# The start of a one-core recommender kernel: first ids loaded alone, both units filled in one go, late weights from SP

## The chip, the cores and the metric

One core of one Trainium2 chip. The metric is the time of one execution on the device, in microseconds; the median of three runs of the kernel before is 1348.38 us.

## The reference

39 embedding tables of 16 columns are read at 1024 x 39 ids. Three layers of a compressed interaction network follow (`_cin_layer`), each of them summed over the 16 columns, and a small tower of three matrix products on the sums and 16 dense features:

```python
e = jnp.stack([tbl_f[ids[:, f]] for f in 39 fields], axis=1)        # B x 39 x 16
for W, b in ((W0, b0), (W1, b1), (W2, b2)):                         # H = 128
    Xi = jnp.einsum('hjk,bjd,bkd->bhd', W.reshape(H, 39, Fi), e, Xi) + b[None, :, None]
    res.append(Xi.sum(axis=2))
h = jnp.concatenate([*res, dense_ctx], axis=1)                      # B x 400
h = relu(h @ W_top1 + b_top1); h = relu(h @ W_top2 + b_top2); y = h @ W_top3
```

The first layer has Xi = e; the reference is float32.

## The kernel before

The batch of 1024 is cut into 8 tiles of 128 examples, a tile into 16 steps i of 8 examples (128 columns: 8 examples x 16), two steps make a pair, four steps a quarter. Each engine walks over the same steps with a `body(t, first, last)` of its own, in an order written out by hand; semaphores join them.

**Embeddings.** POOL gathers rows of the tables with indirect DMAs (`gather(n)`, L438), 320 in all: the first 64 examples come in four units of 16 examples with 5 gathers each (20 gathers), the others in quarters of 32 examples with 10 each. POOL waits for `rows`, the sum of `ids` and `bases` that DVE makes for all 320 columns at once (L748). It does `AHEAD` = 23 gathers before its first step, and 4, 3, 3, 2, 3, 2, ... within the steps (`GATHERS`). SP writes a unit turned into DRAM (`write_turned`, L311), reads it back as `x_f` (L317) and, for all but the first two units, 18 times into `x_lay` (`read_lays`, L326), which takes SP some 8 us of issuing. `fetch_first` does this for the four units in order, `lay_out(t, q)` for the later quarters. The 8 small DMAs of `load_diagonal(t, q)` are issued by SP between them. Units 0 and 1 do not use `read_lays`: PE spreads `x_f` over 117 rows with `first_fill(m)` (L808; m = 0 to 2 is unit 0, m = 3 to 5 unit 1), and ACT (m = 0, 2, 3, 5) and DVE (m = 1, 4) copy the banks to `x_lay` (`first_copy`, L334).

**Layer 0.** DVE multiplies two parts of `x_lay` into `z` (`products(t, i)`, L665), PE sums `z` with `w0` into `cin0` for each pair (`layer0`, L820, seven parts of two passes), ACT and DVE make `x1_hi` and `x1_lo` from it (L478, L686). In a steady tile step i makes `products(t, i + ZLEAD)` with ZLEAD = 4; in tile 0 the dictionaries `PRODUCTS_FIRST` (behind the first `multiply_add` of a step) and `PRODUCTS_LATER` (at the step's end) give the products up to number 11. PE begins the layer 0 of pair i/2 + 1 in an even step i behind the fifth chunk; so step 2 wants products 4 and 5, step 4 products 6 and 7, step 6 products 8 and 9.

**Layer 1.** For each step PE makes ten chunks of four (once three) fields, each in three passes of high and low parts (`three_passes`, L829), five for ACT and five for DVE, in the order `ORDER`; those for DVE belong to the step before. ACT scales its five by `x_bd` into `scaled` (L497), POOL adds them up (L447), DVE multiplies and adds the other 19 fields onto the sum (`multiply_add`, L703) and makes `x2` (L711). PE turns that into `g` (`g_matmul`, L863), once a step, behind `layer0`'s first part where a step has both. `w1_hi` is cast by ACT in four parts (L614), `w1_lo` is subtracted by DVE in twenty (`w1_low`, L744): five, five and ten of them at three places.

**Layer 2 and the tower** of a tile run in steps 2 to 5 of the next tile. Their weights (w2, 2.5 MB, and 1.3 MB of the tower's) are loaded by ACT in step 3 of tile 0 (`load_late`, L598 to L607).

**The start.** SP issues ids, bases, ident, w0a, w0b, spread, mask, b0, b2 and b1 in this order; `s_const` counts six of them (ident, spread, mask, b0, b2, b1). ACT issues the four loads of W1 (2.5 MB) at once. PE waits for `s_const` and then multiplies `ident` by itself four times for each count n from `WARM_FROM` to `WARM_TO` - 1 of gathers issued (L988). Then come the fills of unit 0, layer 0 of pair 0 (which wants `products(0, 0)` and `(0, 1)` of DVE), the transposes for `x_bd`, the fills of unit 1, and the steps.

Of the kernel before, what the change touches and what calls it, by code (L numbers as in the profile page):

```python
# [29 lines left out]
P = 128  # L30
# [63 lines left out]
GQ = UNITS[-1].gathers  # L94
NDENSE, N1, N2 = 16, 512, 256
# [16 lines left out]
ZLEAD = 4  # L112
# [3 lines left out]
PRODUCTS_FIRST = {2: 5, 4: 7, 6: 9, 7: 11}  # L116
PRODUCTS_LATER = {1: 4, 3: 6, 5: 8, 6: 10}
# [5 lines left out]
WARM_FROM, WARM_TO, WARM_STEP = 3, 15, 4  # L123
AHEAD = 23
GATHERS = [4, 3] + [3, 2] * (TILES * GPT // 2 - 1)
# [41 lines left out]
def dlrm_cin_kernel(nc, tables, ids, bases, dense_t, w0a, w0b, b0, w1_t, b1, w2_t, b2,  # L167
                    wt1, bt1, wt2, bt2, wt3, identity, spreads, row_mask, turned, out):
    ctx = ExitStack()
    with ctx:  # L170
# [69 lines left out]
        first_banks = [y_dve[2], y_dve[0], y_dve[1], g_ps, y_dve[2], y_dve[0]]  # L240

        s_ids = sem("ids_loaded")
        s_rows = sem("rows_added")
# [104 lines left out]
        def _(sp):  # L348
            sp.dma_start(ids_sb[:, :], ids).then_inc(s_ids, 16)
            sp.dma_start(bases_sb[:, :], bases).then_inc(s_ids, 16)  # L350
            sp.dma_start(ident[:, :], identity).then_inc(s_const, 16)
            sp.dma_start(w0_two[:, 0], w0a).then_inc(s_w0, 16)
            sp.dma_start(w0_two[:, 1], w0b).then_inc(s_w0, 16)
            sp.dma_start(spread, spreads).then_inc(s_const, 16)
# [3 lines left out]
            sp.dma_start(parts[:, B1, :], bass.AP(b1.tensor, 0, [[0, P], [1, H]])).then_inc(s_const, 16)  # L358

# [112 lines left out]
        def _(act):  # L472
# [91 lines left out]
            def body(t, first, last):  # L564
                for i in range(GPT):
# [3 lines left out]
                    if first and i == 3:  # L569
                        load_late()  # L570
# [27 lines left out]
            def load_late():  # L598

                act.dma_start(w2[:, :, :], w2_t).then_inc(s_w2, 16)  # L600
                act.dma_start(wt1_z[:, :, :], wt1[0:3 * H, :].rearrange("(l p) n -> p l n", p=P)).then_inc(s_top, 16)
                act.dma_start(wt2_sb[:, :, :], wt2.rearrange("(l p) n -> p l n", p=P)).then_inc(s_top, 16)
                act.dma_start(wt3_sb[:, :], wt3).then_inc(s_top, 16)
                act.dma_start(bt1_sb[:, :], bt1).then_inc(s_top, 16)
                act.dma_start(bt2_sb[:, :], bt2).then_inc(s_top, 16)
                act.wait_ge(s_pad, 2)
                act.dma_start(wt1_dense[0:NDENSE, :], wt1[3 * H:3 * H + NDENSE, :]).then_inc(s_top, 16)  # L607

# [6 lines left out]

            for n in range(W1_LOADS):
                js = w1_js(n, W1_LOADS)
                cols = slice(js.start * H, js.stop * H)
                act.dma_start(w1_raw[:, cols], w1_t[:, cols]).then_inc(s_w1[n], 16)
# [9 lines left out]
            w1_high(3)  # L629
            act.wait_ge(s_const, 16 * 6)  # L630
            x1_high(0, 0)
            x_bd_copy(0, 0)
            for m in (3, 5):
                act.wait_ge(s_spread, m + 1)
                first_copy(nc.scalar.copy, m, s_first_act)
# [13 lines left out]
        def _(dve):  # L649
# [64 lines left out]
            def body(t, first, last):  # L714
                for i in range(GPT):
# [3 lines left out]
                    if first and i < 2 * ZLEAD:  # L719
# [27 lines left out]
            dve.wait_ge(s_ids, 32)  # L747
            nc.vector.tensor_tensor(rows[:, :], ids_sb[:, :], bases_sb[:, :], ALU.add).then_inc(s_rows, 1)  # L748
# [11 lines left out]
            for n in range(W1_EARLY):  # L760
                w1_low(n)
            dve.wait_ge(s_spread, 2)
            first_copy(nc.vector.tensor_copy, 1, s_first_dve)
            products(0, 0)
            products(0, 1)
            for n in range(W1_EARLY, W1_MIDDLE):
                w1_low(n)
            x1_low(0, 0)
            res0_sum(0, 0)
            dve.wait_ge(s_spread, 5)  # L770
            first_copy(nc.vector.tensor_copy, 4, s_first_dve)
# [12 lines left out]
        def _(pe):  # L784
# [62 lines left out]
            def dve_chunk(t, i, m):  # L847

                wait(pe, s_steps, t, GPT * STEPS, dve_steps(DC * i + DVE_FREE[m]))
                if t == 0 and i == 0:  # L850
                    pe.wait_ge(s_first_act, 4)
                    pe.wait_ge(s_first_dve, 2)
                    pe.wait_ge(s_w1lo, w1_pieces(dve_j(m)))
# [135 lines left out]
            pe.wait_ge(s_xf_first[0], 16)  # L989
            for m in range(FILLS // 2):  # L990
                first_fill(m)
# [5 lines left out]
            pe.wait_ge(s_first_act, 1)  # L997
            pe.wait_ge(s_first_dve, 1)
            for m in range(FILLS // 2, FILLS):
                first_fill(m)  # L1000
# [80 lines left out]
```

## Time and profile before

| what | value |
|---|---|
| three runs, median (lowest to highest) | 1348.38 us (1347.62 to 1351.68) |
| the profiled execution's own time | 1353.15 us |
| its span, first to last instruction | 1351.1 us |
| busy PE, DVE, POOL, ACT | 97%, 80%, 78%, 63% of the span |
| chain that ended last, by engine | PE 92%, DVE 3%, issue 1%, POOL 1%, DMA 1%, ACT's queue 1% |
| mean granted clock of TensorE | 0.989 |

The span is taken from one profiled execution; about 2 us lie around it. Times in a timeline are from the start of the span. A busy PE is not PE at its peak: its records overlap, and at the lower clock they are twice as long and still count as busy. "idle before" is the time that the engine stood still before an instruction, with what ended the wait.

### The profile page before, as it was taken

How to read it: one execution, taken by the hardware profiler on the slowest of the kernel's cores; microseconds unless marked ns; L12 is line 12 of the kernel's file. 1: busy time of each engine (PE TensorE's matmuls, PEld its weight loads, DVE VectorE, ACT ScalarE, POOL GpSimd, SP SyncE). 2: the span in 40 equal slices, each digit the busy share in tenths (PEclk: the TensorE clock that was granted, in tenths of full speed). 3: DMA queues.
4: the chain of work that ended last, by engine and by line, in shares of the span. 5: the costliest groups of instructions: out<-in, count | busy, mean ns of one | idle time of the engine just before them, and what ended most of it. 6: DMA issues, size and time to landing. Idle time of an engine off the chain costs nothing.

```text
span 1351.1 us, 22904 instructions
## 1 busy us (share of the span) xinstructions
PE 1307.2 (97%) x6280; PEld 1077.0 (80%) x6280; DVE 1077.1 (80%) x2846; ACT 856.6 (63%) x2873; POOL 1048.8 (78%) x836
## 2 busy tenths in 40 slices
PE   4868999999999999999999999999999999999998
PEld 4656888888888787888888888887888878888887
DVE  2756999589977999688996899868996789968884
ACT  1534777477756677567775677657775677756773
POOL 5656899589976899678996799868997789967662
PEclk9878999999999999999999999999999999999999
DMA  5251022222211222202222111222222022220100
GB/s 136 51 169 48 13 51 55 54 53 51 46 36 35 55 54 55 53 5 53 54 55 54 46 37 37 51 50 54 55 53 53 6 55 55 55 54 18 40 1 1
DMA packets 132485, 66.01 MB, mean 49 GB/s; under 512 B 100911, under 2 KB 108793, under 8 KB 132229
## 3 DMA queue, kind: packets, MB, share of 16 engines
q1 hardware_dynamic: 119477, 55.42, 16.2%
q0 software_dynamic: 10240, 2.64, 2.6%
q10 hardware_dynamic: 2640, 6.49, 1.4%
q8 instruction: 50, 0.82, 0.2%
q14 instruction: 78, 0.64, 0.2%
HBM read 57.78 MB, written 4.13 MB: 46 GB/s over the span
## 4 chain that ended last, share of the span: by engine, by line
PE 92%; DVE 3%; issue 1%; POOL 1%; DMA 1%; ACTq 1%; ACT 1%; SPq 0%; DVEq 0%; POOLq 0%
PE y_act L829 32%; PE y_dve L829 30%; PE cin L820 14%; PE misc L874 5%; PE g_ps L863 5%; DVE parts L703 2%; PE misc L886 1%; PE y_dve L988 1%; POOL parts L447 1%; PE misc L896 1%; DVE z L665 1%; PE misc L799 1%; DMA parts<-in_b 1%; DVE w_lo L744 1%; PE misc L888 0%
## 5 line engine op out<-in xcount | busy, mean ns | idle before, releaser
L497 ACT ACTIVATE scaled<-y_act,x_bd 128x128 f32<-128x128 f32 x2560 | 723.4, 373 | 426.7 <-PE y_act L829 400.5
L703 DVE SCALAR_TENSOR_TENSOR parts<-y_dve,x_bd,parts 128x128 f32<-128x128 f32 x2432 | 668.8, 340 | 218.4 <-PE y_dve L829 217.3
L447 POOL TENSOR_TENSOR parts<-parts,scaled 128x512 f32<-128x512 f32 x384 | 571.9, 1489 | 123.4 <-ACT scaled L497 103.5
L438 POOL DMA_INDIRECT emb<-in_tables,rows x320 | 308.8, 965 | 61.9 <-POOL parts L447 27.3
L829 PE MATMUL y_act<-w_hi,x_hi 128*128 128x512 f32 x640 | 325.4, 508 | 7.0 <-ACT scaled L497 7.0
L829 PE MATMUL y_dve<-w_hi,x_hi 128*128 128x512 f32 (+1 forms) x640 | 288.0, 450 | 1.9 <-DVE parts L703 1.9
L820 PE MATMUL cin<-z,w 117*128 117x256 f32 (+1 forms) x896 | 272.4, 387 | 13.5 <-DVE z L665 13.5
L829 PE MATMUL y_act<-w_hi,x_lo 128*128 128x512 f32 x640 | 253.0, 395 | 0.0
L829 PE MATMUL y_act<-w_lo,x_hi 128*128 128x512 f32 x640 | 251.9, 394 | 0.0
L829 PE MATMUL y_dve<-w_hi,x_lo 128*128 128x512 f32 (+1 forms) x640 | 245.4, 383 | 0.0
L829 PE MATMUL y_dve<-w_lo,x_hi 128*128 128x512 f32 (+1 forms) x640 | 244.7, 382 | 0.0
L447 POOL TENSOR_TENSOR parts<-scaled 128x512 f32<-128x512 f32 x128 | 167.8, 1311 | 92.3 <-issue 48.0
L820 PEld LDWEIGHTS cin<-z,w 117*128 117x128 f32 (+1 forms) x896 | 172.5, 194 | 49.2 <-DVE z L665 11.9
L665 DVE TENSOR_TENSOR z<-x_lay 117x1024 f32<-117x1024 f32 x128 | 208.0, 1626 | 1.6 <-ACT x_lay L334 1.6
L711 DVE TENSOR_REDUCE x<-parts 128x128 f32<-128x640 f32 x128 | 166.7, 1303 | 4.4
L829 PEld LDWEIGHTS y_act<-w_hi,x_hi 128*128 128x128 f32 x640 | 120.8, 189 | 41.5 <-ACT scaled L497 15.2
L829 PEld LDWEIGHTS y_dve<-w_hi,x_hi 128*128 128x128 f32 x640 | 120.9, 189 | 36.0 <-DVE parts L703 14.7
L829 PEld LDWEIGHTS y_act<-w_hi,x_lo 128*128 128x128 f32 x640 | 120.8, 189 | 27.3
L829 PEld LDWEIGHTS y_act<-w_lo,x_hi 128*128 128x128 f32 x640 | 121.7, 190 | 21.7 <-issue 0.6
L829 PEld LDWEIGHTS y_dve<-w_lo,x_hi 128*128 128x128 f32 x640 | 121.5, 190 | 21.7
L829 PEld LDWEIGHTS y_dve<-w_hi,x_lo 128*128 128x128 f32 x640 | 120.7, 189 | 21.7
L486 ACT COPY g_sb<-g_ps 128x320 f32<-128x320 f32 x128 | 96.4, 753 | 8.9 <-PE g_ps L863 8.9
(71 smaller groups left out, 620.7 us busy)
## 6 DMA issues: line engine op xcount, KB each, us to landing
x_lay<-turned SPq DMA_DIRECT2D x540, 78.0 KB
emb<-in_tables,rows POOLq DMA_INDIRECT x320, 2.5
x_diag<-x_bd SPq DMA_DIRECT2D x256, 9.8 KB
w<-in_w_t ACTq DMA_DIRECT2D x1, 2496.0 KB, 11.2
x_f<-turned SPq DMA_DIRECT2D x30, 78.0 KB
turned<-emb SPq DMA_DIRECT2D x30, 72.0 KB
g_sb<-in_w_t ACTq DMA_DIRECT2D x3, 640.0 KB, 7.8
turned<-emb SPq DMA_DIRECT2D x30, 48.0 KB
```

What stands on the lines that cost most here:

```text
L438: nc.gpsimd.indirect_dma_start(out=emb[:, q % RING, n % GQ * D:(n % GQ + 1) * D], out_offset=None, in_=tables, in_offset=bass.IndirectOffs ...
L447: nc.gpsimd.tensor_tensor(out_, a, b, ALU.add).then_inc(s_pool, 1)
L486: nc.scalar.copy(g_sb[:, :, GB * i:GB * i + GB].rearrange("k j b -> k b j"), g_ps[:, 0:GB * FJ].rearrange("k (b j) -> k b j", b=GB)).then_ ...
L497: ins = nc.scalar.activation(to[:, k * H:(k + 1) * H], y_act[(AC * i + m) % ACT_BANKS][:, k * H:(k + 1) * H], ACT.Copy, scale=x_bd[:, i, j ...
L665: nc.vector.tensor_tensor(to.rearrange("r (m n) c -> r m n c", m=NA), lay[:, 0:NA, :].unsqueeze(2).broadcast_to([KR, NA, NB, P]), lay[:, N ...
L703: nc.vector.scalar_tensor_tensor(out=acc, in0=bank[:, k * H:(k + 1) * H], scalar=x_bd[:, i, j:j + 1], in1=acc, op0=ALU.mult, op1=ALU.add). ...
L711: nc.vector.tensor_reduce(x2[:, i % 2, :], parts[:, first:first + JC + 1, :].rearrange("p s h -> p h s"), AX_X, ALU.add).then_inc(s_x2, 1)
L744: nc.vector.tensor_tensor(w1_lo[:, cols], w1_raw[:, cols], w1_hi[:, cols].bitcast(F32), ALU.subtract).then_inc(s_w1lo, 1)
L820: ins = nc.tensor.matmul(cin0, w0[0:rows, k, :], z[0:rows, pair % 2, k, :], start=(k == 0), stop=(k == KT - 1))
L829: ins = nc.tensor.matmul(bank[:, 0:hi - lo], x[:, i % 4 * P:(i % 4 + 1) * P], w[:, lo:hi], start=(p == 0), stop=(p == 2))
L863: nc.tensor.matmul(g_ps[:, 0:GB * FJ], x2[:, i % 2, :], x_diag[:, q % 2, i % QG, :, :], start=True, stop=True).then_inc(s_g, 1)
L874: ins = nc.tensor.matmul(misc[:, 0:P], w2[:, j, :], g_sb[:, j, :], start=(j == 0), stop=(j == F - 1))
```

## The change

The ids and bases of the first 20 gathers are loaded and added alone; the other 300 columns come last on SP's queue, and DVE adds them after five pieces of `w1_lo`. POOL waits for that sum before gather 20. ACT issues the loads of W1 only when the first ids have landed. On SP's queue `spread` and the small constants go ahead of w0a and w0b. PE fills from unit 0 and unit 1 one after the other, then does ten more products of `ident` (`WARM_MORE`), and only then layer 0 of pair 0; two of the fills go to the banks `y_act`. The warming before goes over seven counts instead of twelve. `load_late` is issued by SP after `lay_out(0, 3)` instead of by ACT in step 3. `AHEAD` is 24, and POOL does 3 gathers in step 0 instead of 4. In tile 0 the products 4 to 11 are made in steps 1 (4 and 5), 2 (6), 3 (7) and 4 to 7 (8 to 11), instead of steps 1, 2, 3, 4, 5, 6, 6 and 7. The copies of m = 3, 4 and 5 go ahead of the work on `x1`. Where the diff below has a line of "..." in the removed `load_late`, the lines are those that SP gets, with `act` for `sp`.

```diff
@@ -94,2 +94,3 @@
 GQ = UNITS[-1].gathers
+FIRST_GATHERS = UNITS[FIRST_UNITS].first
 NDENSE, N1, N2 = 16, 512, 256
@@ -115,4 +116,4 @@
 FILLS = NA + NB
-PRODUCTS_FIRST = {2: 5, 4: 7, 6: 9, 7: 11}
-PRODUCTS_LATER = {1: 4, 3: 6, 5: 8, 6: 10}
+PRODUCTS_FIRST = {1: 4, 3: 7}
+PRODUCTS_LATER = {1: 5, 2: 6}
 X_BD_PLACES = [13, 1, 6, 9]
@@ -122,5 +123,5 @@
 W1_EARLY, W1_MIDDLE = 5, 10
-WARM_FROM, WARM_TO, WARM_STEP = 3, 15, 4
-AHEAD = 23
-GATHERS = [4, 3] + [3, 2] * (TILES * GPT // 2 - 1)
+WARM_FROM, WARM_TO, WARM_STEP, WARM_MORE = 4, 11, 4, 10
+AHEAD = 24
+GATHERS = [3, 3] + [3, 2] * (TILES * GPT // 2 - 1)
 
@@ -239,5 +240,6 @@
         last_h2_banks = [g_ps, y_dve[0]]
-        first_banks = [y_dve[2], y_dve[0], y_dve[1], g_ps, y_dve[2], y_dve[0]]
+        first_banks = [y_dve[2], y_dve[0], y_dve[1], g_ps, y_act[1], y_act[0]]
 
         s_ids = sem("ids_loaded")
+        s_ids_first = sem("first_ids_loaded")
         s_rows = sem("rows_added")
@@ -348,8 +350,9 @@
         def _(sp):
-            sp.dma_start(ids_sb[:, :], ids).then_inc(s_ids, 16)
-            sp.dma_start(bases_sb[:, :], bases).then_inc(s_ids, 16)
+            def load_ids(gs, loaded):
+
+                sp.dma_start(ids_sb[:, gs], ids[:, gs]).then_inc(loaded, 16)
+                sp.dma_start(bases_sb[:, gs], bases[:, gs]).then_inc(loaded, 16)
+
+            load_ids(slice(0, FIRST_GATHERS), s_ids_first)
             sp.dma_start(ident[:, :], identity).then_inc(s_const, 16)
-            sp.dma_start(w0_two[:, 0], w0a).then_inc(s_w0, 16)
-            sp.dma_start(w0_two[:, 1], w0b).then_inc(s_w0, 16)
-            sp.dma_start(spread, spreads).then_inc(s_const, 16)
             sp.dma_start(mask[:, :], row_mask).then_inc(s_const, 16)
@@ -358,2 +361,6 @@
             sp.dma_start(parts[:, B1, :], bass.AP(b1.tensor, 0, [[0, P], [1, H]])).then_inc(s_const, 16)
+            sp.dma_start(spread, spreads).then_inc(s_const, 16)
+            sp.dma_start(w0_two[:, 0], w0a).then_inc(s_w0, 16)
+            sp.dma_start(w0_two[:, 1], w0b).then_inc(s_w0, 16)
+            load_ids(slice(FIRST_GATHERS, ALL_GATHERS), s_ids)
 
@@ -406,2 +413,13 @@
 
+            def load_late():
+
+                sp.dma_start(w2[:, :, :], w2_t).then_inc(s_w2, 16)
+                sp.dma_start(wt1_z[:, :, :], wt1[0:3 * H, :].rearrange("(l p) n -> p l n", p=P)).then_inc(s_top, 16)
+                sp.dma_start(wt2_sb[:, :, :], wt2.rearrange("(l p) n -> p l n", p=P)).then_inc(s_top, 16)
+                sp.dma_start(wt3_sb[:, :], wt3).then_inc(s_top, 16)
+                sp.dma_start(bt1_sb[:, :], bt1).then_inc(s_top, 16)
+                sp.dma_start(bt2_sb[:, :], bt2).then_inc(s_top, 16)
+                sp.wait_ge(s_pad, 2)
+                sp.dma_start(wt1_dense[0:NDENSE, :], wt1[3 * H:3 * H + NDENSE, :]).then_inc(s_top, 16)
+
             def body(t, first, last):
@@ -410,2 +428,4 @@
                 lay_out(t, 3)
+                if first:
+                    load_late()
                 if not first:
@@ -435,2 +455,4 @@
                 q = n // GQ
+                if n == FIRST_GATHERS:
+                    pool.wait_ge(s_rows, 2)
                 if n % GQ == 0 and q >= RING:
@@ -568,4 +590,2 @@
                         wait(act, s_xbd, t, QUARTERS, i // QG + 1)
-                    if first and i == 3:
-                        load_late()
                     for m in range(AC):
@@ -597,13 +617,2 @@
 
-            def load_late():
-
...
-
             def w1_high(n):
@@ -615,2 +624,3 @@
 
+            act.wait_ge(s_ids_first, 32)
             for n in range(W1_LOADS):
@@ -629,5 +639,2 @@
             w1_high(3)
-            act.wait_ge(s_const, 16 * 6)
-            x1_high(0, 0)
-            x_bd_copy(0, 0)
             for m in (3, 5):
@@ -635,2 +642,5 @@
                 first_copy(nc.scalar.copy, m, s_first_act)
+            act.wait_ge(s_const, 16 * 6)
+            x1_high(0, 0)
+            x_bd_copy(0, 0)
             act.wait_ge(s_w0sum, 1)
@@ -718,3 +728,3 @@
                         multiply_add(*before, 0)
-                    if first and i < 2 * ZLEAD:
+                    if first and i < ZLEAD:
                         if i in PRODUCTS_FIRST:
@@ -746,4 +756,8 @@
 
-            dve.wait_ge(s_ids, 32)
-            nc.vector.tensor_tensor(rows[:, :], ids_sb[:, :], bases_sb[:, :], ALU.add).then_inc(s_rows, 1)
+            def add_bases(gs):
+
+                nc.vector.tensor_tensor(rows[:, gs], ids_sb[:, gs], bases_sb[:, gs], ALU.add).then_inc(s_rows, 1)
+
+            dve.wait_ge(s_ids_first, 32)
+            add_bases(slice(0, FIRST_GATHERS))
             nc.vector.memset(wt1_dense[:, :], 0.0).then_inc(s_pad, 1)
@@ -761,2 +775,4 @@
                 w1_low(n)
+            dve.wait_ge(s_ids, 32)
+            add_bases(slice(FIRST_GATHERS, ALL_GATHERS))
             dve.wait_ge(s_spread, 2)
@@ -765,2 +781,4 @@
             products(0, 1)
+            dve.wait_ge(s_spread, 5)
+            first_copy(nc.vector.tensor_copy, 4, s_first_dve)
             for n in range(W1_EARLY, W1_MIDDLE):
@@ -769,4 +787,2 @@
             res0_sum(0, 0)
-            dve.wait_ge(s_spread, 5)
-            first_copy(nc.vector.tensor_copy, 4, s_first_dve)
             products(0, 2)
@@ -850,4 +866,2 @@
                 if t == 0 and i == 0:
-                    pe.wait_ge(s_first_act, 4)
-                    pe.wait_ge(s_first_dve, 2)
                     pe.wait_ge(s_w1lo, w1_pieces(dve_j(m)))
@@ -988,5 +1002,8 @@
                     nc.tensor.matmul(y_dve[1][:, 0:P], ident[:, :], ident[:, :], start=True, stop=True)
-            pe.wait_ge(s_xf_first[0], 16)
-            for m in range(FILLS // 2):
-                first_fill(m)
+            for half in range(2):
+                pe.wait_ge(s_xf_first[half], 16)
+                for m in range(half * FILLS // 2, (half + 1) * FILLS // 2):
+                    first_fill(m)
+            for k in range(WARM_MORE):
+                nc.tensor.matmul(misc[:, 0:P], ident[:, :], ident[:, :], start=True, stop=True)
             pe.wait_ge(s_w0sum, 1)
@@ -996,6 +1013,4 @@
             x_stage_two(0, 0)
-            pe.wait_ge(s_first_act, 1)
-            pe.wait_ge(s_first_dve, 1)
-            for m in range(FILLS // 2, FILLS):
-                first_fill(m)
+            pe.wait_ge(s_first_act, 4)
+            pe.wait_ge(s_first_dve, 2)
             tiles(pe, body)
```

## Rows read from the trace of the kernel before

**Rows 1.** Timeline of PE: start, us, what, [idle before it, and what ended it]

```profile
16.72 13.68 PE L988 MATMUL y_dve<-ident 128*128 128x128 f32 x96 [16.72 <-DMA parts<-in_b]
30.33 2.85 PE L808 MATMUL y_dve<-x_f,scaled 60*117 60x256 f32 x12
36.34 6.31 PE L820 MATMUL cin<-z,w 117*128 117x256 f32 x14 [3.16 <-DVE z L665]
...
45.72 0.50 PE L829 MATMUL y_act<-w_hi,x_hi 128*128 128x512 f32 x1
...
70.98 1.22 PE L820 MATMUL cin<-z,w 117*128 117x256 f32 x2 [5.18 <-DVE z L665]
...
89.40 0.79 PE L829 MATMUL y_act<-w_hi,x_hi 128*128 128x512 f32 x1 [6.32 <-ACT scaled L497]
...
103.21 0.70 PE L820 MATMUL cin<-z,w 117*128 117x256 f32 x2 [2.53 <-DVE z L665]
...
125.36 1.22 PE L820 MATMUL cin<-z,w 117*128 117x256 f32 x2 [2.58 <-DVE z L665]
...
146.79 0.60 PE L820 MATMUL cin<-z,w 117*128 117x256 f32 x2
...
165.09 0.60 PE L820 MATMUL cin<-z,w 117*128 117x256 f32 x2
```

**Rows 2.** Windows view: us; busy PE, PEld, DVE, ACT, POOL; granted clock, DMA share, GB/s

```profile
70.00:76.00 6.00, 5.02 (x11) 3.84 (x12) 1.96 (x5) 1.42 (x5) 3.20 (x3) 0.52 0.44 86
```

**Rows 3.** Timeline of DVE, the columns of rows 1

```profile
7.76 0.49 DVE L748 CUSTOM_DVE_ANT_0 rows<-ids_sb,bases_sb 128x640 uint16<-128x640 uint16 x1 [7.76 <-DMA bases_sb<-in_bases]
...
33.83 2.36 DVE L665 TENSOR_TENSOR z<-x_lay 117x1024 f32<-117x1024 f32 x2 [0.79 <-ACT x_lay L334]
...
43.26 0.48 DVE L686 SCALAR_TENSOR_TENSOR x_lo<-cin,b_sb,x_hi 128x256 fp32r<-128x256 f32 x1 [5.39 <-ACT x_hi L478]
...
48.72 9.82 DVE L744 TENSOR_TENSOR w_lo<-g_sb,w_hi 128x256 fp32r<-128x256 f32 x10
...
65.44 2.27 DVE L665 TENSOR_TENSOR z<-x_lay 117x1024 f32<-117x1024 f32 x1
...
183.72 1.62 DVE L665 TENSOR_TENSOR z<-x_lay 117x1024 f32<-117x1024 f32 x1
```

**Rows 4.** Timeline of the SP queue: start, us of issuing, what

```profile
17.20 0.39 SPq L311 DMA_DIRECT2D turned<-emb  x1
...
22.76 1.39 SPq L311 DMA_DIRECT2D turned<-emb  x3
25.61 0.33 SPq L317 DMA_DIRECT2D x_f<-turned  x1
...
43.49 7.39 SPq L326 DMA_DIRECT2D x_lay<-turned  x18
...
69.94 1.50 SPq L311 DMA_DIRECT2D turned<-emb  x3
```

**Rows 5.** Timeline of the ACT queue: the longest issue of `load_late`

```profile
80.64 4.89 ACTq L604 DMA_DIRECT2D bt_sb<-in_bt  x1
```

**Rows 6.** Timeline of POOL, the columns of rows 1

```profile
8.54 1.09 POOL L438 DMA_INDIRECT emb<-in_tables,rows  x1 [8.09 <-DVE rows L748]
...
20.38 0.94 POOL L438 DMA_INDIRECT emb<-in_tables,rows  x1 [0.30 <-issue]
...
49.06 1.55 POOL L447 TENSOR_TENSOR parts<-scaled 128x512 f32<-128x512 f32 x1 [10.39 <-ACT scaled L497]
```

**Rows 7.** DMA, us from issue to landing: three loads, then the gathers before 60 us

```profile
bases_sb<-in_bases SPq DMA_DIRECT2D x1, 160.0 KB, 6.5
...
x_f<-turned SPq DMA_DIRECT2D x1, 60.0 KB, 1.8
...
mask<-in_row_mask SPq DMA_DIRECT2D x1, 4.0 KB, 11.3
...
DMA to landing us min/median/max: 2.3/2.5/6.5
```

More of the change, by code:

```diff
@@ L596, in body @@
                             y_copy(t - 1)
-            def load_late():
[L600 to L607, printed above, removed]
             def w1_high(n):
@@ L629, in _ @@
             w1_high(3)
+            for m in (3, 5):
+                act.wait_ge(s_spread, m + 1)
+                first_copy(nc.scalar.copy, m, s_first_act)
             act.wait_ge(s_const, 16 * 6)
@@ L632, in _ @@
             x_bd_copy(0, 0)
-            for m in (3, 5):
-                act.wait_ge(s_spread, m + 1)
-                first_copy(nc.scalar.copy, m, s_first_act)
             act.wait_ge(s_w0sum, 1)
```

## The prediction

> **What bounds the kernel now.** The page gives PE 97% of the span and 92% of the chain that ended last, DVE 80%, POOL 78%. So only time at which PE stands, or runs slowly, can be won. I read PE's timeline for such places next [rows 1]. They all lie in the first tenth of the span. PE waits 16.72 us for the constants and then multiplies `ident` to 30.4; waits 3.16 for `z`; runs layer 0 of pair 0 slowly (14 passes of 256 columns in 6.31, 0.45 us each, where the 12 passes of unit 0's fills, as wide, took 2.85, 0.24 each); starts the steps at 45.72; and then stands 5.18 us before step 2's layer 0, 6.32 in step 3, 2.53 in step 4 and 2.58 in step 6. From step 8 (146.79) to step 10 (165.09) a pair takes 18.3 us, and I found no such wait there. The windows view adds the clock: in the 6 us behind the 5.18 of idle time the granted clock is 0.52, that is 1.2 GHz for nearly all of them [rows 2]. Last come the timelines of the engines that released PE [rows 3 to 6] and the landing times [rows 7].
>
> I compare two points of the kernel: the layer 0 of step 2 (70.98) and that of step 8 (146.79), 75.8 us apart where three free pairs would take 54.9. Behind step 8 I expect the old pace, so the whole change is the shift of step 8.
>
> **Ids alone.** The bases are the second load of SP. They took 6.5 us [rows 7] beside 2.5 MB of W1, so they left at 7.76 - 6.5 = 1.26 [rows 3]. Now they are small and ACT holds W1 back. The nearest price is `x_f`'s 1.8 us; the bounds are 1.8 and the old 6.5, and I take 1.8, as nothing else of size is on the queues. The sum then starts at 3.1 to 3.2 instead of 7.76, and the gathers at 3.9 instead of 8.54 [rows 6]: 4.6 us earlier. Unit 1 hangs on the tenth gather. It began at 20.38, SP wrote at 22.76, read `x_f` at 25.61 [rows 4], and that landed 1.8 later, at 27.4. All shifted by 4.6: 15.8, 18.2, 21.0, 22.8. The new wait of POOL before gather 20 falls at about 29; behind it are queued gathers and additions. The 300 other columns are last of some 4 MB that had all landed by 16.7 before [rows 1]; even with W1 2.6 us later that is 20, so the wait costs nothing. DVE's second addition costs at most the 0.49 of the first and lies before unit 0's copies. Holding W1 back delays `w1_hi` by the same 2.6 us; ACT had idle time there, and its last cast is wanted only by the late pieces of `w1_lo`.
>
> **Both fills in one go.** PE starts warming when `spread` and the small loads are in, by about 9, since w0 (0.8 MB) no longer stands ahead of them. Seven counts make 56 passes. The 96 of before took 13.68, 0.14 each; the last count waits for the tenth gather's issue at 16.7, so warming ends at about 17.5. The 12 passes of 2.85 us are the three fills of one unit. Unit 0's `x_f` lands by 19 (its write of 17.20 [rows 4], 2.6 to 4.6 earlier, plus 2.85 and 1.8), its fills end by 21.9; ACT and DVE copy, and `products(0, 0)` and `(0, 1)` take 2.36 [rows 3], so `z` is there by 25. Unit 1's fills run from 22.8 to 25.7. The ten more products are 20 passes: at 0.14 at most 2.9, at the pace of a warmed engine about 1.8; I take 1.8. Layer 0 runs from 27.5; at the fills' 0.24 its 14 passes take 3.4, to 30.9. The 3.16 of waiting and 2.9 of slow clock go, and so does the fill of unit 1 between layer 0 and the steps. `x1_lo` then starts at 31.5 instead of 43.26, and PE starts the steps at 32.0 instead of 45.72.
>
> **DVE is late next.** Before, it went from `x1_lo` over a copy and two products to ten pieces of `w1_lo` at 48.72, 5.5 us later. Now the copy is done already: 0.9 us for `x1_lo` and the sum, 2.4 for products 2 and 3, and the pieces start at 34.7. They took 9.82 for ten beside POOL's additions, which began 3.3 us after the steps [rows 6]; that relation stays, so I take 9.8 again, to 44.5. From there to the product at 65.44 it took 6.9 us (19 multiply-adds, the x1 work of a pair, `x2`). The change puts products 4 and 5 both in step 1. A product costs from 1.18 (half of 2.36) to 2.27; I take 1.62, as in a steady step. So product 5 ends at 44.5 + 6.9 + 3.2 = 54.6, and PE starts step 2's layer 0 there instead of at 70.98: **16.4 us won**. Bounds of the pieces and products: 2 less, 1.3 more. PE still idles a few us before this point, so I expect the low clock to follow as now, 6 x (1 - 0.52) = 2.9 us.
>
> **Steps 2 to 8.** Product 6 now ends step 2 and 7 is in step 3, 8 in step 4, 9 in step 5, each at least one step ahead of its use, so the waits of 2.53 and 2.58 and the slow stretches behind them go. ACT's step 3 has no loads ahead of it, so the 6.32 and its slow stretch go too. Three pairs at 18.3 and 2.9 of slow clock put step 8 at 54.6 + 54.9 + 2.9 = 112.4, where it was 146.79: **34.4 us won** in all. The cover of this: `x_lay` must be there. SP is ahead by 4.6, so unit 3's layouts are issued by 46.3 (50.9 before) and the first diagonal by 51.6; it is wanted at 54.6. Quarter 2 hangs on gather 30, the last of step 1 in both kernels; SP's write of 69.94 comes at about 55.5, its layouts are out by 68 and landed by 70, and product 8 wants them in step 4, at about 75.
>
> **Late weights on SP.** Seven issues: one took 4.89 on ACT [rows 5], the six others at least 0.46 each (1.39 for three) [rows 4]; 7.7 at least, 34 if all were like the longest; I take 10, near what ACT's step lost. They stand behind `lay_out(0, 3)`, which ends at about 103, and ahead of `dense`, the second diagonal of this tile's rest and tile 1's layouts. Mask, 4 KB, took 11.3 us behind 1 MB on the same queue and beside W1 [rows 7], so I let these 3.8 MB take 14. The diagonal, issued by 119 and landed by 121, is wanted at step 10, 130.7. That is cost nothing, with 10 us to spare; layouts of tile 1 come after that. The one gather fewer in step 0 and AHEAD's one more cancel.
>
> **Sum.** Profiled execution 1353.15 - 34.4 = 1318.7. The median shown is 4.8 below that execution; 1348.4 - 34.4 = **1314.0**.
>
> **Rivals.**
> (a) PE cools before layer 0. It idles about a us before and after unit 0's fills. For it: 3.16 of idle time was enough before. Against: each gap is shorter. Unit 1's fills and layer 0 would take twice their time, 5 more: 1319.
> (b) W1 takes the gathers' gain. The first gathers now run beside all of W1, and the slowest of before needed 6.5 us to land where 2.5 is the middle [rows 7]. If the tenth still lands with W1's end, the start moves 2 instead of 4.6: 1316.6. The Trainium skill, DMA: Bandwidth & Descriptors, "Queues, rings and completion order", says that a DMA engine takes its queues in turn, a packet from each; by that the gathers wait for W1's packets but not for its end. The 6.5 fits waiting and does not tell which.
> (c) DVE does not idle in step 1 and PE keeps its clock, or `w1_lo` is quicker: 3 to 5 less, 1310.
> (d) SP is the next bound: the queue with the late weights holds the diagonal or tile 1's layouts 20 us longer than I think (issues like the 4.89). 10 us spare are eaten, 10 lost, and a slow stretch: 1326.
> (e) Slower: POOL and DVE meet otherwise. A product takes 1.18 alone and 2.27 at 65.44, while POOL adds; 0.65 more than the 1.62 of a steady step [rows 3]. If the shift leaves the two at another phase, each of the 120 later steps could carry that. It decides only from the point at which DVE's work fills the step of 9.15 us; DVE is busy 80%, which speaks against it. With 0.34 of each 0.65 on the path, 120 x 0.34 = 41 us are lost against 34.4 won: 1355. The Trainium skill, SBUF — State Buffer, "Who interferes with whom", has a DVE instruction with two SBUF inputs contend with a GpSimd one that reads SBUF, so that one blocks the other; the rows of 1.18 and 2.27 agree. By that alone the phase could settle either way.
> (f) Ids do not come earlier and the warming is short: 4.6 + 3 lost, 1321.6.
>
> **Chances.** The forecast as it stands 0.50 (own range 1310 to 1318), (a) 0.16, (b) 0.11, (c) 0.08, (d) 0.05, (f) 0.04, (e) 0.03 and 0.03 for a gain given back to under 4 us elsewhere. The range leaves out (d), (e), the gain given back and the far part of (c), 0.15 in all: 1307 to 1323; the bounds of DVE's terms, 2 less and 1.3 more, lie within it. A measurement of this kernel can tell about 0.3%, 4 us. So faster 0.94, same 0.03, slower 0.03.
>
> **What would show it.** Right: first gather at 3.9, unit 1 filled by 26, layer 0 of pair 0 at 0.24 a pass and done by 31, step 2's layer 0 near 55, step 8's near 112, no idle time of PE in steps 3, 4 and 6, none for want of what stands behind the 7 loads on SP. Wrong: a granted clock of 0.5 around 28; a `cin` that waits for `z` in steps 4 to 8; a pair longer than 18.3 later on; `g_ps` that waits for `x_diag`.

## The result, and the profile after

The changed kernel took 1328.5 us, median of four runs (1327.35 to 1329.15), beside 1349.24 for the kernel before (four runs): a ratio of 0.984, with an interval of 0.983 to 0.986. It is faster by 20.7 us; forecast were 34.4, and a range of 1307 to 1323. The profiled execution took 1329.15 us (span 1327.4), 24.0 less than the profiled one of before, which lay 3.9 above its own median. So 24.0 stands against 34.4, and the other 3.3 of the median's miss are between executions.

PE's timeline of the changed kernel answers to [rows 1]; line numbers have moved (L988 is now L1002, L808 L824, L820 L836, L829 L845).

```profile
10.77 9.35 PE L1002 MATMUL y_dve<-ident 128*128 128x128 f32 x56 [10.77 <-DMA scaled<-in_spreads]
23.32 5.27 PE L824 MATMUL y_dve<-x_f,scaled 60*117 60x256 f32 x12 [3.21 <-DMA x_f<-turned]
28.39 1.91 PE L824 MATMUL g_ps<-x_f,scaled 60*117 60x256 f32 x4
30.10 3.62 PE L824 MATMUL y_act<-x_f,scaled 60*117 60x256 f32 x8
33.65 4.19 PE L1008 MATMUL misc<-ident 128*128 128x128 f32 x20
37.67 3.19 PE L836 MATMUL cin<-z,w 117*128 117x256 f32 x14
...
42.21 0.47 PE L845 MATMUL y_act<-w_hi,x_hi 128*128 128x512 f32 x1 [0.98 <-DVE x_lo L696]
...
59.92 0.44 PE L845 MATMUL y_dve<-w_hi,x_hi 128*128 128x384 f32 x1 [2.33 <-DVE parts L713]
...
65.95 0.70 PE L836 MATMUL cin<-z,w 117*128 117x256 f32 x2
...
121.07 0.60 PE L836 MATMUL cin<-z,w 117*128 117x256 f32 x2
```

The two points of the prediction are the last two rows: step 2's layer 0 at 65.95 (forecast 54.6, before 70.98) and step 8's at 121.07 (forecast 112.4, before 146.79). So 25.7 us were won at step 8, and about 1.7 of them are given back behind it. The waits for `z` in steps 2, 4 and 6 and the stall of step 3 are gone, as forecast; 20.7 of the 25.7 come from the 55.1 us between the two points, where before there were 75.8. Only 5.0 come from the start, where 16.4 were expected. The first two rows say why PE began late: warming ended at 20.1 (10.77 + 9.35), and `x_f` of unit 0 was there only at 23.32. What follows runs slowly: 12 passes of a fill in 5.27 where [rows 1] have 2.85. The windows view has the clock (columns as in [rows 2]):

```profile
24.00:26.00 2.00, 2.00 (x6) 1.46 (x6) 0.00 (x0) 0.59 (x1) 1.39 (x3) 0.50 0.24 40
28.00:30.00 2.00, 2.00 (x6) 1.56 (x5) 0.75 (x1) 1.37 (x2) 1.53 (x2) 0.50 0.39 77
38.00:40.00 2.00, 2.00 (x11) 1.76 (x10) 0.00 (x0) 0.00 (x0) 0.00 (x0) 1.00 0.15 39
```

The granted clock was 0.50 of 2.4 GHz from 24 on, and full again only at layer 0. SP's queue has what PE waited for. First a line of before, of the read of unit 0's `x_f`, which belongs to the 17.20 of [rows 4]; then the changed kernel:

```profile
19.46 0.34 SPq L317 DMA_DIRECT2D x_f<-turned  x1
```

```profile
16.16 0.38 SPq L313 DMA_DIRECT2D turned<-emb  x1
21.52 0.35 SPq L319 DMA_DIRECT2D x_f<-turned  x1
21.91 1.40 SPq L313 DMA_DIRECT2D turned<-emb  x3
24.69 0.33 SPq L319 DMA_DIRECT2D x_f<-turned  x1
```

Before, unit 0's write was issued at 17.20 and its read 2.26 us later. Now the write is issued only 1.0 earlier, though the first gather began 4.5 us earlier, and takes 5.36. The DMA view, of issues in this stretch, has `x_f` with 1.8 us as before, but the last of W1's four loads, issued at about 5.3, with 15.0. The last of SP's bulk loads, the other columns of the bases, landed at 20.8 (issued at 6.20, 14.6 us). Unit 1's write (21.91) stands directly behind unit 0's read on SP's queue, and itself took only 2.8. POOL and DVE, for [rows 6] and [rows 3]:

```profile
4.04 1.09 POOL L460 DMA_INDIRECT emb<-in_tables,rows  x1 [3.59 <-DVE rows L759]
...
45.53 3.51 POOL L469 TENSOR_TENSOR parts<-scaled 128x512 f32<-128x512 f32 x1 [10.30 <-ACT scaled L519]
```

```profile
41.47 0.48 DVE L696 SCALAR_TENSOR_TENSOR x_lo<-cin,b_sb,x_hi 128x256 fp32r<-128x256 f32 x1 [7.06 <-ACT x_hi L500]
...
44.47 3.44 DVE L754 TENSOR_TENSOR w_lo<-g_sb,w_hi 128x256 fp32r<-128x256 f32 x10
55.45 1.12 DVE L713 SCALAR_TENSOR_TENSOR parts<-y_dve,x_bd,parts 128x128 f32<-128x128 f32 x4 [7.54 <-POOL parts L469]
...
64.68 1.21 DVE L675 TENSOR_TENSOR z<-x_lay 117x1024 f32<-117x1024 f32 x1
```

The ten pieces of `w1_lo` took 3.44 instead of 9.82 us. Now it is POOL's first addition that is long: 3.51 where [rows 6] have 1.55. DVE's pieces began 1.06 us ahead of it; before, they were ahead too, by 0.34 (48.72 and 49.06). DVE then waited 7.54 us for POOL's fourth addition. The last line is product 5; it ended at 65.89, and PE began step 2's layer 0 at 65.95.

### The profile page after: what moved, and what is told of

Its sections match the earlier page's. It is cut to its first block, busy times and chain, and to the rows that moved or that the text cites. A ratio compares the mean times of both kernels' runs of the same rounds, so it can differ in the third digit from the quotient of the medians.

```text
span 1327.4 us, 22862 instructions
## 1 busy us (share of the span) xinstructions
PE 1301.9 (98%) x6260; PEld 1073.7 (81%) x6260; DVE 1072.3 (81%) x2847; ACT 858.5 (65%) x2873; POOL 1050.8 (79%) x836
## 3 DMA queue, kind: packets, MB, share of 16 engines
q1 hardware_dynamic: 121301, 59.32, 17.5%
## 4 chain that ended last, share of the span: by engine, by line
PE 92%; DVE 3%; POOL 2%; issue 2%; DMA 1%; ACT 0%; ACTq 0%; SPq 0%; POOLq 0%; DVEq 0%
PE y_act L845 32%; PE y_dve L845 30%; PE cin L836 14%; PE misc L888 5%; PE g_ps L877 5%; DVE parts L713 2%; PE misc L900 1%; POOL parts L469 1%; PE misc L910 1%; PE misc L815 1%; POOL emb L460 1%; DMA emb<-in_tables,rows 1%; PE misc L902 0%; PE y_dve L824 0%; DMA turned<-emb 0%
## 5 line engine op out<-in xcount | busy, mean ns | idle before, releaser
L845 PE MATMUL y_act<-w_hi,x_hi 128*128 128x512 f32 x640 | 323.7, 506 | 1.7 <-DVE x_lo L696 1.0
L845 PE MATMUL y_dve<-w_hi,x_hi 128*128 128x512 f32 (+1 forms) x640 | 287.2, 449 | 5.0 <-DVE parts L713 5.0
L836 PE MATMUL cin<-z,w 117*128 117x256 f32 (+1 forms) x896 | 265.9, 379 | 0.1
L845 PE MATMUL y_act<-w_hi,x_lo 128*128 128x512 f32 x640 | 252.4, 394 | 0.0
L845 PE MATMUL y_act<-w_lo,x_hi 128*128 128x512 f32 x640 | 250.9, 392 | 0.0
L845 PE MATMUL y_dve<-w_hi,x_lo 128*128 128x512 f32 (+1 forms) x640 | 244.6, 382 | 0.0
L845 PE MATMUL y_dve<-w_lo,x_hi 128*128 128x512 f32 (+1 forms) x640 | 244.0, 381 | 0.0
L836 PEld LDWEIGHTS cin<-z,w 117*128 117x128 f32 (+1 forms) x896 | 168.7, 189 | 33.2 <-DVE z L675 0.5
L845 PEld LDWEIGHTS y_dve<-w_hi,x_hi 128*128 128x128 f32 x640 | 120.4, 188 | 40.0 <-DVE parts L713 19.0
L845 PEld LDWEIGHTS y_act<-w_hi,x_hi 128*128 128x128 f32 x640 | 120.4, 188 | 35.2 <-ACT scaled L519 8.6
L845 PEld LDWEIGHTS y_act<-w_hi,x_lo 128*128 128x128 f32 x640 | 120.2, 188 | 27.2
L845 PEld LDWEIGHTS y_act<-w_lo,x_hi 128*128 128x128 f32 x640 | 121.3, 190 | 21.6
L845 PEld LDWEIGHTS y_dve<-w_lo,x_hi 128*128 128x128 f32 x640 | 121.1, 189 | 21.3
L845 PEld LDWEIGHTS y_dve<-w_hi,x_lo 128*128 128x128 f32 x640 | 120.3, 188 | 21.6
```

Of the source, the lines that this page charges most:

```text
L836: ins = nc.tensor.matmul(cin0, w0[0:rows, k, :], z[0:rows, pair % 2, k, :], start=(k == 0), stop=(k == KT - 1))
L845: ins = nc.tensor.matmul(bank[:, 0:hi - lo], x[:, i % 4 * P:(i % 4 + 1) * P], w[:, lo:hi], start=(p == 0), stop=(p == 2))
```

## Experiments

Each edit is against the changed kernel. Two marks are compared with the times: step 2's and step 8's layer 0 in the profiled execution. Run 13 below is the changed kernel once more, and its step 2 comes 6.6 us earlier than in the profile above. So a difference of a few microseconds in the first mark is not shown to be the edit's unless the trace has the row that makes it.

A third mark parts the start from the rest: `x1_lo` (41.47 above). From it to step 2's layer 0 it took 24.5 us in the changed kernel and in runs 1 to 5 and 7, and 22.3 in runs 6, 9, 10 and 11. From step 2 to step 8 it took 55.1 in all of these but run 7. Run 13 has 25.4 and 54.2, which together are the same 79.6 within 0.1. So nearly all that the runs 1 to 5 differ by lies ahead of `x1_lo`, where one program's executions differ too.

**1. The bytes ahead of unit 0**

```diff
-            sp.dma_start(w0_two[:, 0], w0a).then_inc(s_w0, 16)
-            sp.dma_start(w0_two[:, 1], w0b).then_inc(s_w0, 16)
-            load_ids(slice(FIRST_GATHERS, ALL_GATHERS), s_ids)
...
                 fetch_first(unit)
+                if unit == 0:
+                    sp.dma_start(w0_two[:, 0], w0a).then_inc(s_w0, 16)
+                    sp.dma_start(w0_two[:, 1], w0b).then_inc(s_w0, 16)
+                    load_ids(slice(FIRST_GATHERS, ALL_GATHERS), s_ids)
```

> Edit against the changed kernel: w0a, w0b and the other 300 columns of ids and bases (1.1 MB) are issued by SP behind unit 0's read of x_f instead of ahead of unit 0's write. Theory 1 (the 1.1 MB on SP's own queue hold unit 0's gathers and its write, which took 5.4 us instead of 2.3): unit 0's x_f read is issued at 19 or before instead of 21.52, PE never idles over 1.5 us before the fills, the six fills take under 7 us instead of 10.3, and step 2's layer 0 comes at 60 to 62 instead of 65.95; 1324. Theory 2 (W1, 2.5 MB, on ACT's queue ahead of ACT's two writes holds them): the read stays within 1 us of 21.5 and the time within 2 us of 1328.5.

1326.57 us (1323.74 to 1327.32). SP's queue:

```profile
14.91 0.39 SPq L313 DMA_DIRECT2D turned<-emb  x1
17.19 0.34 SPq L319 DMA_DIRECT2D x_f<-turned  x1
...
19.28 1.56 SPq L313 DMA_DIRECT2D turned<-emb  x3
25.02 0.34 SPq L319 DMA_DIRECT2D x_f<-turned  x1
```

Unit 0's write takes 2.28 again and its read is 4.3 us earlier: the first theory, as far as unit 0 goes. But unit 1's write, now behind the moved 1.1 MB, takes 5.7, and its read comes no earlier than in the changed kernel. PE fills unit 0 at full clock, then idles 2.96, and the granted clock is 0.50 from 28 on. Step 2's layer 0 comes at 63.63, short of the 60 to 62 expected.

**2. W1 behind unit 0**

```diff
             act.wait_ge(s_ids_first, 32)
+            load_w1(range(1))
             w1_high(0)
...
                 write_turned(act, 0, which)
-            w1_high(1)
+            load_w1(range(1, W1_LOADS))
             for m in (0, 2):
...
+            w1_high(1)
```

(`load_w1(ns)` is the old loop over the loads, for the numbers given.)

> Edit: of the four loads of W1 only the first (0.58 MB) is issued when the first ids have landed; the other three (1.9 MB) go behind ACT's two writes of unit 0, and w1_high(1) goes behind the copies of m = 0 and 2. Theory (what stands on the 16 DMA engines beside and ahead of unit 0 sets the start; gathers, writes and loads share them): unit 0's gathers land by 13 instead of 16.16, its write takes 2.3 to 3 instead of 5.4, SP's read of x_f comes at 16 to 17 instead of 21.52; unit 1's read at 21 to 23 instead of 24.69; step 2's layer 0 at 62 to 64. Rival (the bytes are only moved: unit 1's gathers and write now stand beside them): unit 0 earlier, unit 1's read at 24.5 or later, and step 2's layer 0 within 1 us of 65.95.

1329.07 us (1328.56 to 1329.85), step 2's layer 0 at 66.80: the rival. Its gathers landed by 14.8 and its read was issued at 17.10, but the read itself, the same 60 KB, took 7.1 us beside the three loads of W1 on another queue. The DMA view of 17.0 to 17.5 us:

```profile
g_sb<-in_w_t ACTq DMA_DIRECT2D x1, 640.0 KB, 7.2
x_f<-turned SPq DMA_DIRECT2D x1, 60.0 KB, 7.1
```

So its own queue did not protect this small transfer. The Trainium skill, DMA: Bandwidth & Descriptors, "Queues, rings and completion order", has each DMA engine take turns between the queues. No row here shows the turns; the read landed at 24.2, together with the last of W1's loads (the first line), so it was not out before the bulk. Whichever way the 4 MB were laid, unit 1 came no earlier: its reads were issued at 24.69, 25.02 and 24.91 in the changed kernel and these two. The way to it differs. In runs 1 and 2 unit 1's write was issued at 19.28 and 17.82 and itself took 5.7 and 7.1 us beside the moved bytes; in the changed kernel it took 2.8, but stood behind unit 0 on SP's queue.

**3. W1 at once**

```diff
-            act.wait_ge(s_ids_first, 32)
```

> Edit: ACT issues the loads of W1 at once again, without waiting for the first ids. Theory (bytes bound the start: all of the 4 MB must pass before unit 0 is out, so holding W1 back only moves its end): first gather 0.5 to 2 us later, unit 0's x_f read 1.5 to 2.5 us earlier than 21.52, time 1 to 4 us less. Rival (holding W1 back is what gives the gathers their 4.5 us): first gather at 6 to 8, unit 0's read at 22 or later, time 1 to 4 us more.

1322.26 us (1320.96 to 1324.38), step 2's layer 0 at 62.96. Neither theory as written: the gain is larger than the first said, and `x_f` gained less. PE's timeline:

```profile
14.38 8.14 PE L1001 MATMUL y_dve<-ident 128*128 128x128 f32 x56 [14.38 <-DMA scaled<-in_spreads]
22.83 2.85 PE L823 MATMUL y_dve<-x_f,scaled 60*117 60x256 f32 x12 [0.31 <-DMA x_f<-turned]
```

The gathers began at 7.15 instead of 4.04 (the rival's figure), and still unit 0's read was issued at 21.01 instead of 21.52, unit 1's at 24.39. Unit 0's write was issued only at 18.74, just as the last bulk load landed (18.9), and took 2.27. Three microseconds of earlier gathers are worth nothing at `x_f`: they wait for the bytes. The gain in this profile is mostly another one. The constants landed later, so warming ended at 22.5, close to the fills, and unit 0's fills ran at full clock. From the first fill to the end of layer 0 it took 15.0 us, where the changed kernel took 17.5.

**4. Longer warming**

```diff
-WARM_FROM, WARM_TO, WARM_STEP, WARM_MORE = 4, 11, 4, 10
+WARM_FROM, WARM_TO, WARM_STEP, WARM_MORE = 4, 15, 4, 10
```

> Edit: WARM_TO 15 instead of 11, so PE multiplies ident until gather 14 is issued (about 21.5). Theory (the 3.2 us of idle time before unit 0's fills drop the clock, and fills, ident products and layer 0 pay for it): granted clock 1.00 from 22 to 36, fills of a unit in 2.85 us instead of 5.3, layer 0 of pair 0 done by 35 instead of 40.8, the whole 5 to 6 us less: 1323. Rival (x_f and z arrive so late that the clock is not on the path): layer 0 done at 39 to 41, no more than 1 us less.

1326.21 us (1323.7 to 1327.0), step 2's layer 0 at 65.55. Neither theory as written: unit 0's fills took 2.85, but then PE idled 1.37 us for unit 1, the clock fell at about 31, the ten products took 4.63 and layer 0 was done at 40.4. Unit 1 was late here by itself: its read was issued at 26.89, 2.2 us later than in the changed kernel, since the write ahead of it took 4.5 instead of 2.8. So this run closed the first gap and opened a second, and what the first alone is worth it does not show.

**5. No products behind the fills**

```diff
-WARM_FROM, WARM_TO, WARM_STEP, WARM_MORE = 4, 11, 4, 10
+WARM_FROM, WARM_TO, WARM_STEP, WARM_MORE = 4, 11, 4, 0
```

> Edit: WARM_MORE 0 instead of 10, so nothing stands between unit 1's fills and layer 0 of pair 0. z and w0 are there by 31.6, the fills end at 33.65. Theory (the ten products take 4.2 us on the path and give back 3.1 by layer 0 at the full clock): layer 0 runs at 0.45 a pass from 33.7 to 40, x1_lo within 1 us of 41.47, the time within 1 us of 1328.5. Rival (they warm nothing that matters): layer 0 done by 37.5, 3 us less. Rival (without them the clock stays low into the steps): 2 us more.

1324.98 us with a wide spread (1317.61 to 1328.43). In the profiled execution layer 0 took 6.11 from 34.16, `x1_lo` came at 40.87 (41.47 with the products), step 2's layer 0 at 65.36. The first theory: what they cost they give back, to 0.6 us in these profiles.

**6. All of w1_lo early**

```diff
-W1_EARLY, W1_MIDDLE = 5, 10
+W1_EARLY, W1_MIDDLE = 5, 20
```

> Edit: W1_MIDDLE 20 instead of 10, so DVE makes all twenty pieces of w1_lo in its idle time before x1_lo. Theory (DVE's ten late pieces block POOL's first addition, which took 3.51 us instead of 1.55, and POOL's fourth addition ends DVE's wait of 7.5 us): first addition 1.3 to 1.6 us, DVE's first multiply-add 2 us earlier (53.4), step 2's layer 0 at 64 instead of 65.95, 2 us less in all. Rival (POOL's late start hangs on ACT and on its gathers, not on DVE): the additions end as before and nothing is won.

1326.12 us (1319.1 to 1328.35). POOL and DVE:

```profile
45.46 1.28 POOL L469 TENSOR_TENSOR parts<-scaled 128x512 f32<-128x512 f32 x1 [11.15 <-ACT scaled L519]
```

```profile
53.16 1.13 DVE L713 SCALAR_TENSOR_TENSOR parts<-y_dve,x_bd,parts 128x128 f32<-128x128 f32 x4 [8.67 <-POOL parts L469]
```

POOL's first addition took 1.28, DVE's first multiply-add came at 53.16 and step 2's layer 0 at 63.69, 2.3 less: the theory, in the marks. `x1_lo` was at 41.41, so the gain does not come from the start, and the runs 9 to 11 have it too. By time alone it can't be told from the changed kernel. The Trainium skill, SBUF — State Buffer, "Who interferes with whom", says that a DVE instruction with two SBUF inputs contends with a GpSimd one that reads SBUF; 3.51 against 1.28 us agrees. In the changed kernel the addition ended at 49.04, 1.1 us behind the last of the ten pieces, so it was held for the whole row; before, a row of the same kind let an addition through in 1.55.

**7. and 8. Undoing a part**

```diff
+                    if first and i == 3:
+                        load_late()
```

(`load_late` with ACT's queue again, and taken from SP's body.)

> Edit: load_late is issued by ACT in step 3 of tile 0 again, all else as in the changed kernel. Theory (the seven issues hold ACT's scaling and with it PE): PE idles 5 to 7 us in step 3, the clock falls behind it, step 8's layer 0 comes 7 to 9 us later than 121.07; 1336 to 1338. Rival (the changed kernel's step 3 has slack that covers it): less than 3 us.

1334.01 us (1333.4 to 1335.53). PE stood in step 3:

```profile
79.97 0.80 PE L845 MATMUL y_act<-w_hi,x_hi 128*128 128x512 f32 x1 [4.18 <-ACT scaled L506]
```

Step 8's layer 0 came at 126.51, 5.4 later (0.6 of them already there at step 2). Less than the 7 to 9 expected; the issues took ACT 7.9 us, not the 10 of before.

```diff
-PRODUCTS_FIRST = {1: 4, 3: 7}
-PRODUCTS_LATER = {1: 5, 2: 6}
+PRODUCTS_FIRST = {2: 5, 4: 7, 6: 9, 7: 11}
+PRODUCTS_LATER = {1: 4, 3: 6, 5: 8, 6: 10}
...
-                    if first and i < ZLEAD:
+                    if first and i < 2 * ZLEAD:
```

> Edit: the products 4 to 11 of tile 0 at their old places (steps 1, 2, 3, 4, 5, 6, 6, 7). Theory (each old place makes PE's even step wait 2.5 us for z, with a slow stretch behind it): three waits of cin for z in steps 2, 4 and 6, step 8's layer 0 8 to 11 us later than 121.07; 1337 to 1340. Rival (those waits came from DVE's lateness in step 1 alone): under 4 us.

1338.82 us (1332.44 to 1340.19). The three waits were back, and step 8's layer 0 came at 131.34, 10.3 later: the theory.

```profile
69.90 1.22 PE L836 MATMUL cin<-z,w 117*128 117x256 f32 x2 [5.56 <-DVE z L675]
...
92.32 0.70 PE L836 MATMUL cin<-z,w 117*128 117x256 f32 x2 [2.53 <-DVE z L675]
...
112.89 0.70 PE L836 MATMUL cin<-z,w 117*128 117x256 f32 x2 [2.58 <-DVE z L675]
```

But not all of the 10.3 belongs between the two points. Of them 1.5 are there at `x1_lo` (42.98), where the edit does nothing yet, and 2.4 more at step 2. From step 2 to step 8 it took 61.4 instead of 55.1: 6.3 us for the places, and 4.9 for the late weights (60.0 in run 7). That is 11.2 of the 20.7. Both undone together were not run, so how the other 9.5 divide is open.

**9. to 12. Edits together**

Run 9 is the edits of 3. and 6.:

```diff
-W1_EARLY, W1_MIDDLE = 5, 10
+W1_EARLY, W1_MIDDLE = 5, 20
...
-            act.wait_ge(s_ids_first, 32)
```

> Edit: both of the edits that helped, W1 at once (2.9 us earlier at step 2's layer 0, 62.96) and all pieces of w1_lo ahead of x1_lo (2.3 us, 63.69). If the two lie on the path one behind the other they add: step 2's layer 0 at 60.7, 1320. If w1_lo's pieces now delay x1_lo, because DVE's idle time before it is shorter with W1 at once: step 2's layer 0 at 62 to 63, 1322.

1320.35 us (1318.65 to 1323.36), step 2's layer 0 at 60.41: they add. `x1_lo` came at 38.10, as in run 3 (38.47), and 22.3 us lie behind it, as in run 6.

Run 10 is the edits of 2. and 6. (`W1_MIDDLE` at 20, the loads of W1 around unit 0's writes).

> Edit: that of the run before (three loads of W1 behind unit 0's writes) and W1_MIDDLE 20. If both lie on the path: 2.2 us under the run before at step 2's layer 0. If W1 now lands so late that w1_hi and w1_lo end behind x1_lo, the ten pieces delay it: no gain over the run before, or a loss. Against W1 at once with W1_MIDDLE 20 (60.41, 1320.35) I expect the same within 2 us.

1327.71 us (1326.59 to 1328.54), step 2's layer 0 at 65.35, 1.5 under run 2 and not within 2 us of the run above: worse than expected. Behind `x1_lo` the 2.2 us are won here too (22.3); `x1_lo` itself came 0.8 later than in run 2.

Run 11 is run 10 without the products:

```diff
-WARM_FROM, WARM_TO, WARM_STEP, WARM_MORE = 4, 11, 4, 10
+WARM_FROM, WARM_TO, WARM_STEP, WARM_MORE = 4, 11, 4, 0
```

> Edit: that of the run before and WARM_MORE 0. Theory (the ten products take as much as a faster layer 0 gives back): the same as the run before within 1 us, whichever clock layer 0 gets. Rival (with unit 1 earlier the clock is still high at the fills' end, so the products are 2 to 4 us of plain loss): 2 to 4 us under the run before.

1324.02 us (1323.04 to 1325.71), step 2's layer 0 at 61.62, 3.7 under the run before. The clock was low at the fills' end either way, so it is not by the rival's reason. What differs is when the clock came back. Layer 0 without the products took 4.95 us here and 6.11 in 5., where the granted clock was still 0.53 from 38 to 40; the products and layer 0 together took 8.1 in run 10 and 7.1 in the changed kernel. Why the clock came back earlier in one than in the other is open, so neither 0.6 nor 3.7 is a price of the products.

Run 12 is run 9 without the products, by that same line.

> Edit: three of the edits that helped: W1 at once, W1_MIDDLE 20, WARM_MORE 0. Theory (the ten products are 4.6 us on the path, of which a faster layer 0 gives back nothing to 3): layer 0 of pair 0 starts at 29.7 instead of 34.1 and ends by 33 to 36 instead of 37.4; step 2's layer 0 at 56 to 59 instead of 60.4; 1316 to 1319. Rival (layer 0 at the low clock takes all of it): step 2's layer 0 at 60 or later, 1320.

1319.44 us, median of five runs (1319.0 to 1321.4), a ratio of 0.977 to the kernel before, with an interval of 0.976 to 0.978: the best version. PE's timeline:

```profile
29.23 3.27 PE L835 MATMUL cin<-z,w 117*128 117x256 f32 x14 [0.47 <-DVE z L674]
...
35.37 0.47 PE L844 MATMUL y_act<-w_hi,x_hi 128*128 128x512 f32 x1 [2.50 <-DVE x_lo L695]
```

Layer 0 of pair 0 ran from 29.23 to 32.5 at full clock, and step 2's layer 0 came at 58.12, within the 56 to 59 of the theory. With so early a start the fifteen pieces of `w1_lo` stand in front of `x1_lo`: it came at 34.62, 2.0 us behind `x1_hi` (32.60), where in the changed kernel it is 0.5. PE idled 2.50 for it, and from 38 to 40 the granted clock was 0.52.

**13. The changed kernel again**, on the same chip as the run above and in turn with it.

> The changed kernel once more, unaltered, on the chip and in the call of the run before, so that the two can be set side by side: 1328.5 within 1.5 us, step 2's layer 0 at 66 within 1 us. If it came at 1325 or less, part of what the single edits seemed to win was the chip's or the clock's.

1326.73 us, median of five, but from 1320.01 to 1329.53, and the profiled execution is the fastest: 9.1 us under the one shown above, by the same program. Its profile and the one shown above settle the clock's part. PE's timeline and the windows of this execution:

```profile
12.60 8.88 PE L1002 MATMUL y_dve<-ident 128*128 128x128 f32 x56 [12.60 <-DMA scaled<-in_spreads]
22.03 2.85 PE L824 MATMUL y_dve<-x_f,scaled 60*117 60x256 f32 x12 [0.56 <-DMA x_f<-turned]
25.05 1.12 PE L824 MATMUL g_ps<-x_f,scaled 60*117 60x256 f32 x4 [0.17 <-DMA x_f<-turned]
26.00 1.89 PE L824 MATMUL y_act<-x_f,scaled 60*117 60x256 f32 x8
27.82 2.50 PE L1008 MATMUL misc<-ident 128*128 128x128 f32 x20
30.16 3.19 PE L836 MATMUL cin<-z,w 117*128 117x256 f32 x14
...
59.32 0.60 PE L836 MATMUL cin<-z,w 117*128 117x256 f32 x2
...
113.47 0.59 PE L836 MATMUL cin<-z,w 117*128 117x256 f32 x2
```

```profile
24.00:26.00 2.00, 1.83 (x9) 1.20 (x8) 1.16 (x2) 1.08 (x2) 1.39 (x3) 1.00 0.35 55
28.00:30.00 2.00, 2.00 (x19) 2.00 (x20) 2.00 (x6) 0.79 (x2) 1.70 (x2) 1.00 0.43 103
```

`x_f` came 1.3 us earlier and warming ended 1.3 later, so PE idled 0.56 instead of 3.21, the clock stayed at 1.00, and layer 0 ended at 33.3 instead of 40.8. `x_f` came earlier with the bytes: the last bulk load landed at 19.2 instead of 20.8. Of the 7.5 us, 1.3 are the earlier `x_f` and the rest the clock. Step 8 came at 113.47, against 112.4 forecast. My expectation of 1328.5 within 1.5 missed the kernel's own spread. Run 12 is 7.3 us under it by the medians, but that is mostly its steadiness: the lowest of its five times and the lowest of the changed kernel's differ by 1.0, and in the two profiles step 8 comes at 113.25 and 113.47.

## Why the prediction was wrong

**Ids alone: the step that failed.** It had the gathers at 3.9 (they began at 4.04) and shifted all that hangs on them by the same 4.6, with unit 0's `x_f` there by 19 and unit 1's at 22.8. The landing and the writes were priced by rows of a time when nothing else moved. Now the gathers ran beside all 4 MB: unit 0's write was issued at 16.16 and done at 21.5, unit 1's `x_f` landed at 26.5. So of the 4.6 us only 0.9 were left at unit 1 (26.5 where it was 27.4). Rival (b) named this and gave it 2.6 us lost; 3.7 were. Runs 1 to 3 show that moving the bytes to another place or queue does not bring unit 1 forward; unit 0's gathers and write alone can be put ahead of them (runs 1 and 2).

**Warming: the larger term.** 1.8 us for the ten products and full clock for the fills were taken, in the knowledge that 3.16 us of idle time had been enough to lose it. With `x_f` late that very gap arose (3.21), and fills, products and layer 0 ran from 23.32 to 40.8, 17.5 us where 10.9 were counted (two fills at 2.85, 1.8 for the products and 3.4 for layer 0). No row stood behind the 1.8; at full clock, in run 13, the products took 2.5. Rival (a) had it at 1319 for 5 us; (a) and (b) came together, the one because of the other, which the chances treated as apart. Run 13 is nearest to what the forecast described: there the start costs 2.5 us more than forecast and not 10.

**DVE is late next.** The sum was right by 1.3 us (24.5 from `x1_lo` to step 2's layer 0, 23.1 forecast), but for another reason. I took 9.8 for the ten pieces, with DVE as the bound; they took 3.44, POOL's addition was held instead, and DVE waited 7.54 for POOL. The two together are 11.0. Run 6 shows that chain. That it came so near the 9.8 is luck.

**Steps 2 to 8** took 55.1 us where 57.8 were forecast: the waits went as forecast, and the 2.9 for a slow stretch were not needed.

**Late weights on SP** cost nothing, as forecast: seven issues took 9.1 us (10 taken), and no wait for `x_diag` or `x_lay` followed.

**Behind step 8** I forecast the old pace. It held but for the last layer 2, 78 passes in 10.60 us instead of 8.97, with a granted clock of 0.55 from 1312 to 1314; run 13 has 8.97. Both are the same program, so that differs by execution and not by the change. Slower phases of DVE and POOL (rival e) did not come.

So of 34.4: 8.7 are missing at step 8, 1.7 behind it, and 3.3 by the execution that was profiled before.

## What to carry to other kernels

Price a transfer by what moves beside it, not by the same transfer at a quiet time: here an earlier request won nothing while the bytes beside it, on any queue, set the end. Where a stretch of PE sits between two waits, price it at both clocks, and take a late input and a lost clock as one case, since here the first brought the second. When single edits of a start differ by a few microseconds, run the unchanged kernel beside them, and measure each stage from its own first mark: here the kernel's own spread was 9.5 us, as large as what was looked for, while the stretch from `x1_lo` to step 2 repeated to 0.1 us in seven profiles (run 13 has 0.9 more) and showed the gain of 2.2.

## What the runs showed of the hardware

A read of 60 KB took 7.1 us beside 1.9 MB on another queue (run 2), and 1.8 in the changed kernel.

TensorE's clock fell with little idle time ahead of it: in run 3 PE idled 0.31 and 0.62 us before the two units' fills and the granted clock was 0.51 from 28 to 30. It did not fall there in run 13, with 0.56 and 0.17, nor in run 12, with none before the fills. These lie close together, and what decides between them is open.

DVE's ten late pieces of `w1_lo` took 0.34 us each in the changed kernel, and POOL's first addition beside them 3.51; before, in [rows 3] and [rows 6], they took 0.98 each and the addition 1.55. So either engine can be the one that is held. DVE's pieces began first both times, by 1.06 and by 0.34 us, so which of the two began first does not tell which is held.
